# A recurrence on five engines: a small sigmoid ahead of the first pass, and two waits in another order

## The chip, the cores and the metric

The kernel runs on one core of a Trainium2 chip. The core has TensorE (matmuls, written into the accumulators called banks), VectorE (elementwise work), ScalarE (activation functions from tables), GpSimd and SyncE (here it issues transfers). Each engine works through its own queue of instructions in order and is tied to the others by semaphores alone. The metric is the time of one execution on the device in microseconds (us); lower is better. In the profile the engines are called PE (PEld for its weight loads), DVE, ACT, POOL and SP.

## The reference

Two metaformer blocks, one after the other, on an array of 256 x 64 tokens of 128 channels. Each has a triangle-like mixing layer and a token layer; the token layer of the first is a mixture of eight experts, that of the second a recurrent cell. The change touches only the recurrent cell, which the reference computes over one sequence of all 16,384 tokens:

```python
xi, xg, xo = xt @ U_i + b_i, xt @ U_c + b_c, xt @ U_o + b_o     # xf is computed too
def step(carry, xs):
    h, c = carry
    i_t = sigmoid(xi_t + h @ V_i);  f_t = sigmoid(xf_t + h @ V_f)
    g_t = tanh(xg_t + h @ V_c);     o_t = sigmoid(xo_t + h @ V_o)
    c_new = h * c + i_t * g_t
    h_new = o_t * tanh(c_new)
    return (h_new, c_new), h_new
```

`f_t` is not used by `c_new`, so the kernel leaves the f gate out.

## The kernel before

The program is a sequence of phases with a barrier of all engines between most of them: projections and sums of the first mixing layer, dispatch and experts, the second mixing layer, then `recur` (the cell) and `finish` (transposing the states back, adding them to the tokens and storing them). `combine`, the phase ahead of `recur`, ends with preparing the cell's weights `u_w` (for the input) and `v_w` (for the state).

`recur` cuts the sequence into 256 chunks of 64 steps and runs all chunks side by side, as 256 columns. The first pass, `warm`, starts every chunk from zero, only to find the states at the chunks' ends. The second, `main`, starts each chunk from the end of its left neighbour and stores every state. Then VectorE compares the ends with the starts; a third pass, `more`, runs only where some chunk has not settled. In the profiled execution it did not run.

A step is done in two halves of 128 columns, s=0 and s=1, so that one half's work can lie beside the other's. For one half, in order:

- TensorE (`finish` inside `Pass.tensor`, line 1710) adds three matmuls of the state `h` to the banks, in which `prime` (line 1701) has already put the input's part for all columns. For s=1 it first waits for the state and for ScalarE's reading of half 0.
- ScalarE (`Pass.scalar`) takes a sigmoid of two gates (line 1742, 128x256) and of the third (line 1744), and later the tanh of `c` (line 1746).
- VectorE (`Pass.vector`, `stage`) forms `ig` (line 1763), the new `c` (line 1765), then, in `forget`, the product of `h` and `c` for the next half (line 1755), and, once the tanh is there, the new state `h` (line 1774), which signals `stepped`.
- GpSimd (`Pass.gpsimd`, line 1791), in the second pass only, waits for `stepped` and copies the state from `h` to the array of all states. It signals `saved`; VectorE, before writing a place of `h` again, waits that the copy made four half-steps earlier is done.

Semaphores are wrapped in `Flow`: `open` adds the depth once at the start, `done` attaches an increment to an instruction, `ready` and `free` wait. Where an instruction must wait for two semaphores, the kernel places an increment of a semaphore named `paced` behind them, a separate instruction that can carry waits; nobody waits for `paced` itself. The `read` semaphore (depth 4) lets TensorE write the banks: ScalarE opens it once for each of the three passes at the start of its block, and TensorE's first `prime` waits for the first pass's.

The passes' loops run eight steps per iteration. TensorE and VectorE run seven iterations and then the last eight steps written out; ScalarE and GpSimd run eight iterations. Loads of ScalarE's function table are not in the source: the compiler puts them where a block of instructions needs a table that may not be there. The cell's sigmoid and tanh share one table.

Of the kernel before, what the change touches and what calls it, by code (L numbers as in the profile page):

```python
# [12 lines left out]
ACT = mybir.ActivationFunctionType  # L13
# [1053 lines left out]
class TurnTokens:  # L1067
# [19 lines left out]
    def vector(self, dve):  # L1087
        def stats(n, u):
            self.complete.ready(dve, n)
            dve.sem_inc(self.norm.paced, 1)  # L1090
            self.norm.stats(dve, self.group(n), n, u)
        return [(stats, 6), (lambda n, u: self.norm.apply(dve, self.group(n), n, u), 8)]
# [579 lines left out]
class Pass:  # L1672
# [76 lines left out]
    def vector(self, dve, base, base_h):  # L1749
        cell = self.cell  # L1750

        def forget(k, par, s):

            self.stepped.ready(dve, base_h + (k * HALVES + s))
            dve.tensor_tensor(cell.hc[:, s, :], cell.h[:, 1 - par, s, :], cell.c[:, s, :], ALU.mult).then_inc(self.links, 1)

        def stage(k, par, last):

            for s in range(HALVES):
                n = base + (k * HALVES + s)  # L1760
                g, i, o = (cell.open[:, s, gate, :] for gate in range(3))
                self.opened.ready(dve, n)
                dve.scalar_tensor_tensor(cell.ig[:, s, :], g, -0.5, i, ALU.add, ALU.mult).then_inc(self.links, 1)
                dve.wait_ge(self.links, n * 2 + 2)
                self.carried.done(dve.tensor_tensor(cell.c[:, s, :], cell.hc[:, s, :], cell.ig[:, s, :], ALU.add))  # L1765
                if s == 0:
                    forget(k, par, 1)
                elif not last:
                    forget(k + 1, 1 - par, 0)
                self.bounded.ready(dve, n)  # L1770
                if self.stores:
                    self.saved.free(dve, n)
                    dve.sem_inc(cell.paced, 1)
                self.stepped.done(dve.tensor_tensor(cell.h[:, par, s, :], o, cell.g[:, s, :], ALU.mult))  # L1774

        forget(0, 0, 0)
        with dve.Fori(self.first // UNROLL, STEPS // UNROLL - 1) as i:
            for u in range(UNROLL):
                stage(i * UNROLL + u - self.first if self.first else i * UNROLL + u, u % 2, False)
        for step in range(STEPS - UNROLL, STEPS):  # L1780
            stage(step - self.first, step % 2, step == STEPS - 1)
# [155 lines left out]
def recur(nc, chip):  # L1937

    with chip.phase("cell"):
        cell = Cell(chip)  # L1940
        zeroed = chip.sem("zeroed")
        warm = Pass(cell, "warm", STEPS - WARM, False)
        main = Pass(cell, "main", 0, True)
        more = Pass(cell, "more", 0, True)
        per, per_h = STEPS * HALVES, (STEPS + 1) * HALVES

        def rounds(eng, run, skipped=None):

            with eng.If(cell.flag_value(eng, 0) < P):
                run(0)  # L1950
                with eng.If(cell.flag_value(eng, 1) < P):
                    with eng.Fori(1, CHUNKS - 2) as t:
                        with eng.If(cell.flag_value(eng, t) < P):
                            run(t)
                        with eng.Else():
                            if skipped is not None:
                                skipped()
                            else:
                                eng.sem_inc(cell.paced, 1)
                        eng.sem_inc(cell.paced, 1)  # L1960
                    eng.sem_inc(cell.paced, 1)
                eng.sem_inc(cell.paced, 1)

        with nc.Block() as block:
            @block.gpsimd
            def _(pool):
                main.saved.open(pool)
                more.saved.open(pool)
                main.gpsimd(pool, 0, 0)
                rounds(pool, lambda t: more.gpsimd(pool, t * per, t * per_h))  # L1970

            @block.vector
            def _(dve):
                dve.memset(cell.ones, 1.0).then_inc(zeroed, 1)  # L1974
                warm.begin(dve, True, 0)
                warm.vector(dve, 0, 0)
                cell.chain.at(dve, 0)
                warm.stepped.ready(dve, (WARM + 1) * HALVES - 1)
                main.begin(dve, False, 0)
                main.vector(dve, 0, 0)  # L1980
                main.stepped.ready(dve, per_h - 1)
                cell.compare(dve, main, 0)
                main.saved.ready(dve, per - 1)

                def again(t):
                    cell.chain.at(dve, t * (2 + cell.TEST_LINKS) + (2 + cell.TEST_LINKS))
                    more.begin(dve, False, t * per_h)
                    more.vector(dve, t * per, t * per_h)
                    more.stepped.ready(dve, t * per_h + (per_h - 1))
                    cell.compare(dve, more, t + 1)  # L1990
                    more.saved.ready(dve, t * per + (per - 1))
                    dve.sem_inc(cell.paced, 1)

                rounds(dve, again, skipped=lambda: dve.sem_inc(cell.flagged, 1))

            @block.scalar
            def _(act):
                for run in (warm, main, more):
                    run.read.open(act)
                warm.scalar(act, 0)  # L2000
                main.scalar(act, 0)
                rounds(act, lambda t: more.scalar(act, t * per))

            @block.tensor
            def _(pe):
                pe.wait_ge(zeroed, 1)
                warm.tensor(pe, 0, 0)
                main.tensor(pe, 0, 0)
                cell.count(pe, 0)

                def again(t):
                    more.tensor(pe, t * per, t * per_h)
                    cell.count(pe, t + 1)
                rounds(pe, again)
# [116 lines left out]
```

## Time and profile before

| | us |
|---|---|
| median of three runs | 2243.78 |
| the three runs | 2243.34, 2243.78, 2256.92 |
| span of the profiled execution | 2252.9 |
| its busy time: PE, DVE, ACT, POOL | 1768.2, 1463.0, 1255.6, 1185.7 |

The profile is of one execution. Its span runs from its first to its last instruction and is the one time given of that execution; no time of its own is listed beside the span. It lies 9.1 us above the median of the runs and 4.0 below the slowest of them. All times of rows are counted from the span's start. The recurrence fills the stretch from 1838 to 2215 us: the first pass to about 2026, the second from 2027 to 2210, then the comparison. A busy share is read with care here, since every engine waits for another within each step; the timeline, which lists instructions in order of time with what ended the idle time before them, is the view to read.

### The profile page before, as it was taken

What the parts mean: (1) busy time and instruction counts of PE and PEld (TensorE: products, weight loads), DVE (VectorE), ACT (ScalarE), POOL (GpSimd) and SP (SyncE); (2) the same over time, 40 slices, a digit from 0 to 9 for tenths busy, and PEclk for the clock granted to TensorE, in tenths of its full rate; (3) what the DMA queues carried; (4) which work ended last, traced back from release to release, by engine and by line L of the source; (5) the groups of instructions that cost most, each with busy time, mean ns of one, the idle gap of its engine ahead of it and who ended that gap; (6) DMA issues with size and microseconds to landing.
All of it is one profiled execution on the core that took longest, in us unless ns stands there. A gap on an engine that the chain in (4) does not pass through costs nothing. (4 is left out here: it accounts for less than half of the span.)

```text
span 2252.9 us, 48349 instructions
## 1 busy us (share of the span) xinstructions
PE 1768.2 (78%) x11055; PEld 1519.2 (67%) x11055; DVE 1463.0 (65%) x6046; ACT 1255.6 (56%) x3198; POOL 1185.7 (53%) x1844
## 2 busy tenths in 40 slices
PE   6967798896655540899999998477866579999995
PEld 5956688884443340799999998345864357878884
DVE  6965899966876651344444443798238977777776
ACT  5765999953443320556656655344446656655554
POOL 5865777740577777355555555788546520002220
PEclk9989999985555555899999999688986879999998
DMA  4021444422222144322222221773752100000004
GB/s 155 0 76 50 126 121 122 122 62 67 67 81 81 53 137 91 83 75 74 75 78 75 76 77 36 228 224 112 147 123 61 51 1 0 0 0 0 0 0 150
DMA packets 247581, 177.99 MB, mean 79 GB/s; under 512 B 93415, under 2 KB 213541, under 8 KB 247468
## 3 DMA queue, kind: packets, MB, share of 16 engines
q1 hardware_dynamic: 230060, 142.71, 23.6%
q0 software_dynamic: 17408, 34.00, 4.6%
q8 instruction: 43, 0.70, 0.1%
q14 instruction: 70, 0.57, 0.1%
HBM read 123.76 MB, written 54.97 MB: 79 GB/s over the span
## 5 line engine op out<-in xcount | busy, mean ns | idle before, releaser
L1597 POOL DMA_INDIRECT choices<-y,small x288 | 286.1, 993 | 220.5 <-ACT y L1627 150.2
L1279 POOL DMA_INDIRECT sorted_tokens<-work x256 | 249.6, 975 | 138.2 <-issue 77.5
L1660 PEld LDWEIGHTS banks<-w,hidden 128*128 128x128 f32 x2304 | 268.1, 192 | 5.5
L1660 PE MATMUL banks<-w,hidden 128*128 128x128 f32 x2304 | 268.5, 275 | 0.0
L1710 PEld LDWEIGHTS banks<-small 128*128 128x128 f32 x1536 | 193.2, 191 | 62.1 <-issue 32.2
L1710 PE MATMUL banks<-small 128*128 128x128 f32 x1536 | 225.3, 283 | 11.8 <-ACT small L1744 8.6
L1791 POOL COPY work_again<-small 128x128 f32 x128 | 38.3, 299 | 349.5 <-DVE small L1774 349.5
L388 PE MATMUL banks<-ident,small 128*128 128x128 f32 x640 | 119.6, 305 | 121.7 <-ACT small L375 77.4
L1701 PE MATMUL banks<-ab_tiles,small 128*128 (+1 forms) x768 | 210.2, 384 | 1.0 <-DVE small L1974 1.0
L1627 ACT ACTIVATE y<-y,small 128x128 f32<-128x128 f32 x288 | 92.3, 391 | 196.3 <-DVE y L1568 196.3
L375 ACT ACTIVATE small<-small 128x128 f32<-128x128 f32 x384 | 161.7, 483 | 32.4 <-POOL small L352 31.2
L388 PEld LDWEIGHTS banks<-ident,small 128*128 128x128 f32 x640 | 77.7, 158 | 149.7 <-issue 67.9
L1621 ACT ACTIVATE hidden<-banks,ab_tiles 128x512 f32<-128x512 f32 x288 | 174.3, 684 | 0.3 <-PE banks L1649 0.2
L1568 DVE TENSOR_TENSOR y<-banks,ab_tiles 128x512 f32<-128x512 f32 x72 | 49.8, 692 | 186.7 <-PE banks L1660 183.8
L349 POOL TENSOR_TENSOR small<-small 128x4 f32<-128x4 f32 x160 | 165.9, 1037 | 0.0
L1746 ACT ACTIVATE small<-small 128x128 f32<-128x128 f32 x256 | 79.2, 309 | 142.8 <-DVE small L1765 142.8
L643 PE MATMUL banks<-small 128*128 128x128 f32 x1024 | 142.6, 283 | 0.0
L1701 PEld LDWEIGHTS banks<-ab_tiles,small 128*128 128x128 f32 x768 | 127.9, 193 | 9.2 <-DVE small L1974 2.2
L388 PE MATMUL banks<-ident,work 128*128 128x128 f32 x320 | 66.6, 346 | 82.0 <-ACT work L375 61.9
L643 PEld LDWEIGHTS banks<-small 128*128 128x128 f32 x1024 | 124.7, 192 | 4.3 <-issue 0.2
L1649 PE MATMUL banks<-z_hi,w_hi 128*128 128x512 f32 x288 | 119.0, 413 | 0.0
L403 ACT ACTIVATE small<-banks 128x512 f32<-128x512 f32 (+1 forms) x192 | 97.3, 507 | 38.0 <-PE banks L388 37.9
(267 smaller groups left out, 4562.7 us busy)
## 6 DMA issues: line engine op xcount, KB each, us to landing
small<-L_conv_protein_pair SPq DMA_DIRECT2D x128, 256.0 KB
rows<-sorted_tokens SPq DMA_DIRECT2D x72, 262.0 KB, 2.8
ab_tiles<-choices SPq DMA_DIRECT2D x32, 512.0 KB, 3.9
work_again<-L_conv_protein_pair SPq DMA_DIRECT2D x32, 512.0 KB, 7.5
x_tiles<-x SPq DMA_DIRECT2D x32, 256.0 KB, 3.7
work<-x SPq DMA_DIRECT2D x32, 256.0 KB, 2.8
after_mixture<-x_tiles SPq DMA_DIRECT2D x32, 256.0 KB, 2.2
work_again<-after_mixture SPq DMA_DIRECT2D x32, 256.0 KB, 2.7
```

The source lines that it names most:

```text
L349: self.scaled.done(pool.tensor_tensor(self.r[:, u, :], self.var[:, u, :], self.mhalf, ALU.pow))
L375: last = act.activation(self.zn[:, u, t, :], src[:, t, :], ACT.Identity, bias=self.shift[:, u, t:t + 1], scale=self.r[:, u, t:t + 1])
L388: last = pe.transpose(self.chip.banks[:, self.banks[u % 2], k * P:(k + 1) * P], src, self.chip.ident[:, :])
L403: self.kept.done(act.activation(out, self.chip.banks[:, self.banks[u % 2], 0:cols], ACT.Identity, bias=1.0))
L643: last = pe.matmul(out[:, t * P:(t + 1) * P], self.norm.zt[:, u % 2, t * P:(t + 1) * P], self.lin.w, start=True, stop=True)
L1279: pool.indirect_dma_start(out=self.sorted, out_offset=bass.IndirectOffsetOnAxis(ap=where[:, u // BATCH, u % BATCH * G + t, k:k + 1], axis= ...
L1597: pool.indirect_dma_start(out=self.out, out_offset=bass.IndirectOffsetOnAxis(ap=where[:, u, t:t + 1], axis=0), in_=y[:, u % 4, t, :], in_o ...
L1621: bent.done(act.activation(hidden[:, u % 2, h, :], chip.bank(h), ACT.Gelu, bias=bias[:, u % 4, h:h + 1]))
L1649: last = pe.matmul(chip.bank(h), w1[a][:, u % 2, h * P:(h + 1) * P], z[b][:, u % 2, :], start=n == 0, stop=n == 2)
L1660: last = pe.matmul(out[:, t * P:(t + 1) * P], hidden[:, u % 2, h, t * P:(t + 1) * P], w2[:, u % 2, h * P:(h + 1) * P], start=h == 0 and t ...
L1701: pe.matmul(cell.sums(par, g), cell.u_w[:, g, :], x, start=g != 1, stop=True, skip_group_check=True)
L1710: last = pe.matmul(cell.sums(par, g)[:, s, :], cell.v_w[:, g, :], cell.h[:, 1 - par, s, :], start=False, stop=True, skip_group_check=True)
```

## The change

The diff, whole:

```diff
@@ Pass.vector, stage @@
-                self.bounded.ready(dve, n)
                 if self.stores:
                     self.saved.free(dve, n)
                     dve.sem_inc(cell.paced, 1)
+                self.bounded.ready(dve, n)
                 self.stepped.done(dve.tensor_tensor(cell.h[:, par, s, :], o, cell.g[:, s, :], ALU.mult))
@@ recur, ScalarE's block @@
             def _(act):
+                act.wait_ge(zeroed, 1)
+                act.activation(cell.met, cell.ones, ACT.Sigmoid)
                 for run in (warm, main, more):
                     run.read.open(act)
                 warm.scalar(act, 0)
```

`stores` is true for the second pass (and `more`), so the first pass's VectorE program is unchanged. `cell.met` is written again by the comparison before anyone reads it; `zeroed` is the signal of the memset of `cell.ones` (line 1974).

ScalarE's queue at the start of the recurrence, with what each instruction waits for in brackets (names of semaphores begin with the phase, `cell`, and the pass); increments such as the three `open` are not listed and stand between the barrier's branch, or the new activation, and the branch of line 1689, which enters the loop. Before:

```order
L1996 UNCONDITIONAL_BRANCH [waits barrier_Pool_Activation_PE_DVE_SP_release]
L1689 UNCONDITIONAL_BRANCH
L1689 ISA
L1742 ACT_TABLE_LOAD
L1742 ACTIVATE small<-banks 128x256 [waits cell_warm_summed]
L60 REGISTER_ALU
L1744 ACTIVATE small<-banks 128x128 [waits cell_warm_summed]
```

With the change:

```order
L1996 UNCONDITIONAL_BRANCH [waits barrier_Pool_Activation_PE_DVE_SP_release]
L1999 ACT_TABLE_LOAD
L1999 ACTIVATE small<-small 128x1 [waits cell_zeroed]
L1689 UNCONDITIONAL_BRANCH
L1689 ISA
L1742 ACTIVATE small<-banks 128x256 [waits cell_warm_summed]
L60 REGISTER_ALU
L1744 ACTIVATE small<-banks 128x128 [waits cell_warm_summed]
```

The table load has left the loop's body for the place ahead of the loop, and with the new activation it now stands ahead of the three `open` increments.

TensorE's queue at the same place, the same before and after (its branch's line number aside): the first matmul waits for the first pass's `read`, which ScalarE opens, and for the memset.

```order
L2006 UNCONDITIONAL_BRANCH [waits barrier_Pool_Activation_PE_DVE_SP_release]
L1701 MATMUL banks<-ab_tiles,small 128x256 [waits cell_warm_read,cell_zeroed]
L1701 MATMUL banks<-ab_tiles,small 128x256 x2
L1730 UNCONDITIONAL_BRANCH
L1730 ISA
L1710 MATMUL banks<-small 128x128 [waits cell_warm_stepped]
```

VectorE's queue in the second pass's loop, one half-step, as a difference (`bounded` is the tanh's signal, `saved` the copy's):

```order
 L60 REGISTER_ALU
 L1755 TENSOR_TENSOR small<-small 128x128 [waits cell_main_stepped]
-L1774 TENSOR_TENSOR small<-small 128x128 [waits cell_main_bounded,cell_main_saved]
+L1774 TENSOR_TENSOR small<-small 128x128 [waits cell_main_saved,cell_main_bounded]
 L1763 SCALAR_TENSOR_TENSOR small<-small 128x128 [waits cell_main_opened]
 L1764 ISA
```

The listing gives the waits of an unlisted increment to the instruction behind it. Before, the increment of `paced` carried both waits and line 1774 none; now the increment carries the wait for `saved` alone, and line 1774 itself the wait for `bounded`. It is so for all 128 half-steps of the pass.

## Rows read from the trace of the kernel before

**Rows 1.** Table loads of line 1742: durations (min/median/max), first and last start.

```profile
L1742 ACT ACT_TABLE_LOAD  x8: 1283/1283/1283, 1838.8 to 2003.2; - x8
```

**Rows 2.** Groups by line, 1838:2027, then 2027:2211: busy, mean ns | idle before, releaser.

```profile
L1774 DVE TENSOR_TENSOR small<-small 128x128 f32<-128x128 f32 x128 | 37.4, 292 | 22.5 <-ACT small L1746 22.5
...
L1774 DVE TENSOR_TENSOR small<-small 128x128 f32<-128x128 f32 x128 | 37.4, 292 | 40.6 <-ACT small L1746 40.6
```

**Rows 3.** Timeline, first pass: start, duration, engine, instruction [idle before <- releaser].

```profile
1892.07 0.28 DVE L1755 TENSOR_TENSOR small<-small 128x128 f32<-128x128 f32 x1
...
1892.19 0.31 ACT L1746 ACTIVATE small<-small 128x128 f32<-128x128 f32 x1 [0.51 <-DVE small L1765]
...
1892.53 0.29 DVE L1774 TENSOR_TENSOR small<-small 128x128 f32<-128x128 f32 x1 [0.17 <-ACT small L1746]
...
1893.80 0.29 DVE L1774 TENSOR_TENSOR small<-small 128x128 f32<-128x128 f32 x1 [0.17 <-ACT small L1746]
...
1894.21 0.29 DVE L1763 SCALAR_TENSOR_TENSOR small<-small 128x128 f32<-128x128 f32 x1
...
1894.54 0.29 DVE L1765 TENSOR_TENSOR small<-small 128x128 f32<-128x128 f32 x1
...
1894.87 0.31 ACT L1746 ACTIVATE small<-small 128x128 f32<-128x128 f32 x1 [0.52 <-DVE small L1765]
```

**Rows 4.** Timeline, second pass: tanh and state of half 1, the next tanh.

```profile
2078.99 0.31 ACT L1746 ACTIVATE small<-small 128x128 f32<-128x128 f32 x1 [0.54 <-DVE small L1765]
...
2079.47 0.29 DVE L1774 TENSOR_TENSOR small<-small 128x128 f32<-128x128 f32 x1 [0.32 <-ACT small L1746]
...
2081.81 0.31 ACT L1746 ACTIVATE small<-small 128x128 f32<-128x128 f32 x1 [0.54 <-DVE small L1765]
```

**Rows 5.** By stretch, last steps: us, PE, PEld, DVE, ACT, POOL busy, PEclk, DMA, GB/s.

```profile
2188.88:2210.08 21.20, 19.16 (x123) 15.81 (x121) 15.73 (x60) 11.72 (x45) 4.40 (x15) 1.00 0.00 0
2005.95:2025.88 19.93, 19.33 (x130) 16.66 (x128) 15.84 (x60) 12.07 (x45) 0.00 (x0) 1.00 0.00 1
```

**Rows 6.** Timeline of ScalarE, first pass: a loop head, and a sigmoid within.

```profile
1887.99 0.31 ACT L1746 ACTIVATE small<-small 128x128 f32<-128x128 f32 x1 [0.52 <-DVE small L1765]
1888.41 1.28 ACT L1742 ACT_TABLE_LOAD   x1
1889.71 0.38 ACT L1742 ACTIVATE small<-banks 128x256 f32<-128x256 f32 x1
...
1892.40 0.37 ACT L1742 ACTIVATE small<-banks 128x256 f32<-128x256 f32 x1
```

**Rows 7.** Timeline of ScalarE, second pass: a loop head.

```profile
2073.22 0.31 ACT L1746 ACTIVATE small<-small 128x128 f32<-128x128 f32 x1 [0.54 <-DVE small L1765]
...
2073.64 0.38 ACT L1742 ACTIVATE small<-banks 128x256 f32<-128x256 f32 x1
```

**Rows 8.** Timeline, the recurrence's start.

```profile
1838.51 0.06 DVE L1974 MEMSET small<- 128x1 f32 x1 [0.34 <-PEq L992]
1838.62 2.21 PEld L1701 LDWEIGHTS banks<-ab_tiles,small 128*128 128x128 f32 x6 [2.19 <-DVE small L1974]
...
1838.82 1.28 ACT L1742 ACT_TABLE_LOAD   x1 [3.46 <-PEq L992]
```

**Rows 9.** By stretch, from the recurrence's start (columns as in rows 5).

```profile
1838.60:1843.90 5.30, 5.27 (x15) 4.48 (x16) 2.08 (x9) 2.25 (x4) 0.00 (x0) 0.50 0.00 0
```

**Rows 10.** Timeline, second pass: copies of GpSimd beside VectorE's products.

```profile
2074.11 0.29 DVE L1763 SCALAR_TENSOR_TENSOR small<-small 128x128 f32<-128x128 f32 x1
2074.17 0.38 POOL L1791 COPY work_again<-small 128x128 f32 x1 [1.13 <-DVE small L1774]
...
2079.94 0.29 POOL L1791 COPY work_again<-small 128x128 f32 x1 [1.13 <-DVE small L1774]
...
2080.00 0.38 DVE L1765 TENSOR_TENSOR small<-small 128x128 f32<-128x128 f32 x1
```

## The prediction

> **What bounds the kernel now.** The chain of work that ended last covers only the closing transposes and is no help here, so I went to the recurrence by its place in time. Its table-load row [rows 1] puts the first pass from 1838.6 us on. The groups of instructions for that pass and for the second one come next [rows 2]: the product that writes the state (line 1774) is idle 22.5 us before its 128 executions in the first pass and 40.6 us in the second, both times for the tanh of line 1746. That is (40.6 - 22.5) / 128 = 0.14 us more per half-step, with the same arithmetic. The timeline then shows which half it matters for. No engine has work in hand here; a step is a ring of dependent instructions. For the second half (s=1) the ring is tanh, state, three matmuls, first sigmoid, two VectorE products, tanh. In the first pass one turn takes 1894.87 - 1892.19 = 2.68 us, of which tanh start to state start is 0.34 [rows 3]. In the second pass the turn takes 2081.81 - 2078.99 = 2.82, and that one gap is 0.48 [rows 4]. Everything else in the turn is 2.34 us in both. So the second pass is bound by this ring and pays the extra 0.14 in full on every step. The view by stretches agrees: the unrolled last steps, 15 half-steps each and free of loads, take 19.93 us in the first pass and 21.20 in the second, both at full granted clock [rows 5]: 1.27 us over 7.5 steps, 0.17 a step.
>
> **The first edit: eight loads become one.** The table-load row counts eight loads of 1283 ns, one per iteration of the first pass's loop [rows 1]. The timeline at the head of the third iteration shows what one costs [rows 6]: the tanh starts at 1887.99, the load at 1888.41, and the sigmoid follows the load at 1889.71, 1.72 us behind the tanh; within an iteration that distance is 0.21 (1892.19 to 1892.40) [rows 3, 6]. The head thus costs 1.51 us. Not all of it is the load: the second pass has no load, and at its loop head the sigmoid still starts 0.42 behind the tanh (2073.22 to 2073.64) [rows 7], 0.21 more than usual. That part I keep. What goes is 1889.71 - 1888.41 = 1.30 us at seven heads: 7 x 1.30 = 9.1 us. The lower bound is the bare loads, 7 x 1.283 = 9.0; the upper one the whole head, 7 x 1.51 = 10.6. Nothing else covers these loads: TensorE and VectorE both stand still behind the sigmoid.
>
> **Its price at the start.** The eighth load, the first in time, is hidden today: it begins at 1838.82 while TensorE, released by the memset of the ones at 1838.51, has been loading weights since 1838.62 [rows 8]. TensorE's first matmul also waits for the first pass's `read` semaphore, which ScalarE opens. Today that increment stands ahead of the load; in the changed program it stands behind load and small sigmoid, as the rows of ScalarE's and TensorE's program in the section on the change show. So TensorE now starts after the load. The load begins between 1838.51 (when VectorE passes the barrier) and 1838.82, so it ends between 1839.79 and 1840.10. The 128x1 sigmoid is not in the trace; below it is bounded by nothing (the increment need not wait for its end), above by a 128x128 tanh, 0.31 us [rows 3]. The increments and the hop to TensorE cost from 0.1 (memset start to weight load) to 0.31 (memset start to today's load, the increments lying between) [rows 8]. TensorE then starts between 1839.9 and 1840.7, 1.3 to 2.1 us late; I take 1.6, nearer to the lower end as no row makes an increment wait for an activation. This start is on the path: in the stretch from 1838.60 to 1843.90 TensorE is busy 5.27 of 5.30 us at a granted clock of 0.50, its lower level of 1.2 GHz [rows 9]. If the clock rises at the same moment as before, half the delay is won back (0.8); if it rises later, some more steps run slowly, which I bound at 3.4. Price: +1.6, from +0.8 to +3.4. The wait for the ones costs nothing, since the memset is over long before the load.
>
> **The second edit: the gap in the second pass.** A separate VectorE instruction, the increment of `paced`, carried the waits for tanh and copy, and the product followed it bare. After the change the increment waits for the copy alone and the product itself waits for the tanh, as in the first pass. The copy it waits for is that of four half-steps earlier, so this wait is over when reached; what was behind it in VectorE's queue is only the product. The increment now runs in the idle time ahead of the tanh's end. That cover is just wide enough: the product of line 1755 lasts 0.28 and VectorE then idles 0.17 before the state in the first pass [rows 3], against 0.14 for the increment. Then the gap falls from 0.48 to 0.34 and the turn from 2.82 to 2.68: 64 x 0.14 = 9.0 us. If the increment were only half covered, or not at all, the gain would be 4.5 or nothing; the upper bound is the rate of the unrolled steps, 64 x 0.17 = 10.9. Because the first pass shows the very form that results, I take 9.0.
>
> GpSimd's copies move with the state. Today one starts 0.47 us behind the state's start (2079.47 to 2079.94) [rows 4, 10]. Set into the first pass's rhythm, the copy of half 0 would start at 1893.80 + 0.47 = 1894.27, between the two products of half 1 at 1894.21 and 1894.54 [rows 3], 0.06 behind the first. The rows show what such nearness does: a product that starts 0.06 behind a copy (2079.94 and 2080.00) takes 0.38 in place of 0.29; a copy that starts 0.06 behind a product (2074.11 and 2074.17) takes 0.38 itself and the product its usual 0.29 [rows 10]. VectorE would be first, so GpSimd pays and nobody waits for it. If the order flipped, 64 x 0.09 = 5.8 us would be lost.
>
> On this overlap the Trainium skill, page "SBUF — State Buffer", section "Who interferes with whom", speaks against the change: a VectorE instruction with two SBUF inputs and a GpSimd one that reads SBUF lock each other out, and the later one waits until the first has finished. This trace does not bear that out: the product 0.06 behind a copy of 0.29 would then last 0.52, and took 0.38. By the rule the sum would be about zero (rival C); by the rows it stands.
>
> **Sum.** -9.1 + 1.6 - 9.0 = -16.5 us, 0.7%. The profiled execution has a span of 2252.9 us, 9.1 above the median of the runs and 4.0 below their slowest; nothing in the change depends on where that surplus lies, so I take the difference off the median: 2243.8 - 16.5 = 2227.3 us.
>
> **Rivals.** (A) As summed: 2227.3. With its own bounds from -10.6 + 0.8 - 10.9 = -20.7 to -9.0 + 3.4 - 4.5 = -10.1, it reaches from 2223.1 to 2233.7. Chance 0.60.
> (B) The second pass keeps most of its time, because the increment is as dear ahead of the tanh, or because copies and products collide in the wrong order. For it: the cover is only as wide as the increment. Against: 0.17 idle and an instruction that waits for nothing. With no gain there, -9.1 + 1.6 = -7.5: 2236.3; with the flipped order alone, -10.7: 2233.1. Chance 0.24.
> (C) Whole instructions lock each other out: the copy at 1894.27 waits for the first product's end at 1894.50, runs 0.29 to 1894.79, and the second product, due at 1894.54, is 0.25 late on every step: 64 x 0.25 = 16 us, so -16.5 + 16 = about 2243. The 0.38 of [rows 10] speaks against it. Chance 0.04.
> (D) Slower: TensorE, idle 1.6 us longer before the first pass, stays at its lower clock far into it. In the last steps of the second pass weight loads are busy 15.81 us of 21.20 [rows 5]; at half clock 31.6, so 10.4 per 7.5 steps or 1.4 a step. It decides from 16.5 / 1.4 = 12 steps on; 20 steps would give 2243.8 - 16.5 + 28 = 2255. Against: in this trace the clock was at full for the last steps of that pass, after every idle gap of the loads [rows 5]. Chance 0.04.
> (E) The load comes back in the loop, or the change does not reach the hardware as listed: +1.6 - 9.0 gives 2236.4. The program's rows say otherwise. Chance 0.02.
> The last 0.06 is for gains beyond A's bounds and luck of the runs, which spread by 13.6 us.
>
> **How the numbers follow.** About 1% is what a measurement of this kernel can tell from no change: 22.4 us, so below 2221.4 or above 2266.2. Faster needs more than all of A's upper bounds together: 0.06. Slower needs D at its worst or slow luck: 0.03. Within 1%: 0.91. The range reaches from a little below A's best end, 2222, to past B, 2240; C, D and the luck lie outside.
>
> **What would show it.** One table load in the profile, near 1838.6, and no gap of 1.3 us at the heads of the first pass. First weight load of line 1701 about 1.6 us later after the barrier. Idle time before line 1774 in the second pass down from 40.6 to about 22 us, tanh to state 0.34, a turn of 2.68. Line 1765 back from 0.38 and 0.32 toward 0.29, and some copies longer, near 0.38. Wrong would be: the gap staying above 0.40, first products of a half at 0.38, a granted clock of 0.50 beyond the first step, or a load under line 1742.

## The result, and the profile after

The changed kernel takes 2233.01 us (median of 7 runs, 2229.90 to 2239.31). The kernel before, timed beside it and together with the runs shown earlier, takes 2256.92 us (median of 7, 2243.34 to 2258.86). The ratio is 0.9927, 95% interval 0.9904 to 0.9950. It is not the quotient of the two medians, which is 0.9894: the runs before lie in two groups, three near 2243.5 us and four near 2258, and their median falls into the upper one. The kernel is faster by 0.7%, which is small, but 1 lies clear of the interval. Timed once more (run e9 below), the ratio was 0.9916, 0.9902 to 0.9930. The sizes of the parts are read from the traces, which are finer.

The place to look is the recurrence. I cut it into three stretches in each trace: from the memset of the ones to the third state, which holds the rise of TensorE's clock; from there to the last state of the first pass; and from there to the last state of the second pass. The view by stretches, first for the kernel before (columns as in [rows 5]):

```profile
1838.51:1847.86 9.35, 9.23 (x40) 8.06 (x41) 4.22 (x17) 3.86 (x10) 0.00 (x0) 0.67 0.00 1
1847.86:2025.88 178.02, 168.14 (x1120) 144.73 (x1119) 133.35 (x500) 110.34 (x382) 0.00 (x0) 1.00 0.00 0
2025.88:2210.08 184.20, 180.76 (x1147) 147.88 (x1146) 137.38 (x518) 103.69 (x384) 37.86 (x127) 1.00 0.00 0
```

and after, with the last steps of each pass, which answer to [rows 5], below:

```profile
1838.44:1846.58 8.14, 7.89 (x40) 7.06 (x41) 4.23 (x17) 4.00 (x11) 0.00 (x0) 0.79 0.00 1
1846.58:2015.69 169.11, 168.19 (x1120) 144.76 (x1119) 133.51 (x500) 101.47 (x375) 0.00 (x0) 1.00 0.00 0
2015.69:2192.26 176.57, 173.12 (x1147) 148.34 (x1146) 140.21 (x517) 103.40 (x384) 42.73 (x127) 1.00 0.00 0
1995.76:2015.69 19.93, 19.33 (x130) 16.65 (x128) 15.84 (x60) 12.09 (x45) 0.00 (x0) 1.00 0.01 1
2172.20:2192.26 20.06, 18.25 (x123) 15.71 (x121) 16.02 (x59) 11.92 (x45) 4.88 (x15) 1.00 0.00 1
```

The first pass loses 178.02 - 169.11 = 8.91 us behind its start, the second 184.20 - 176.57 = 7.63. The last steps of the first pass are unchanged at 19.93 us, as they must be; those of the second come down from 21.20 [rows 5] to 20.06. The start is 1.21 us shorter, but at a granted clock of 0.79 in place of 0.67 (PEclk, the third column from the right); the experiments show that this is not the change. ScalarE's busy time in the first pass falls by 8.87 us, close to seven loads of 1.28.

The table load, as in [rows 1]:

```profile
L1999 ACT ACT_TABLE_LOAD  x1: 1283/1283/1283, 1838.4 to 1838.4; - x1
```

VectorE's wait for the tanh, as in [rows 2]; the state's group in the first pass, then three groups of the second:

```profile
L1774 DVE TENSOR_TENSOR small<-small 128x128 f32<-128x128 f32 x128 | 37.4, 292 | 22.3 <-ACT small L1746 22.3
...
L1763 DVE SCALAR_TENSOR_TENSOR small<-small 128x128 f32<-128x128 f32 x128 | 38.9, 304 | 9.5 <-ACT small L1742 3.7
L1765 DVE TENSOR_TENSOR small<-small 128x128 f32<-128x128 f32 x128 | 38.0, 297 | 4.4
L1774 DVE TENSOR_TENSOR small<-small 128x128 f32<-128x128 f32 x128 | 37.4, 292 | 22.4 <-ACT small L1746 22.4
```

One load is left, and the second pass idles 22.4 us before the state in place of 40.6. The timeline of the second pass shows, from 2069.52 on, one turn of half 1, and in it and ahead of it what GpSimd's copies now meet:

```profile
2066.04 0.29 POOL L1791 COPY work_again<-small 128x128 f32 x1 [0.97 <-DVE small L1774]
2066.05 0.43 DVE L1763 SCALAR_TENSOR_TENSOR small<-small 128x128 f32<-128x128 f32 x1 [0.17 <-ACT small L1742]
...
2069.52 0.31 ACT L1746 ACTIVATE small<-small 128x128 f32<-128x128 f32 x1 [0.52 <-DVE small L1765]
...
2069.86 0.29 DVE L1774 TENSOR_TENSOR small<-small 128x128 f32<-128x128 f32 x1 [0.17 <-ACT small L1746]
...
2071.55 0.29 DVE L1763 SCALAR_TENSOR_TENSOR small<-small 128x128 f32<-128x128 f32 x1
2071.60 0.40 POOL L1791 COPY work_again<-small 128x128 f32 x1 [0.97 <-DVE small L1774]
...
2072.20 0.31 ACT L1746 ACTIVATE small<-small 128x128 f32<-128x128 f32 x1 [0.51 <-DVE small L1765]
```

The gap from tanh to state is 0.34 and the turn, from one tanh of half 1 to the next, 2.68, as forecast. The copy of half 0 comes 0.05 us behind the first product of half 1 and takes 0.40. But the two are so close that the order flips where the loop's head disturbs it: at 2066.04, in the second step of an iteration, the copy was first and the product took 0.43. Thirteen of the 128 products of line 1763 took 0.37 to 0.43: seven of half 0 in the first step of an iteration, five of half 1 in the second, and one in the pass's first step. The group's busy time is 38.9 us in place of 37.4 without such meetings (e5 below).

The start, where the prediction expected TensorE to be late, as in [rows 8]:

```profile
1838.37 1.28 ACT L1999 ACT_TABLE_LOAD   x1 [1.89 <-PEq L992]
1838.44 0.06 DVE L1974 MEMSET small<- 128x1 f32 x1 [0.34 <-PEq L992]
...
1838.66 1.44 PEld L1701 LDWEIGHTS banks<-ab_tiles,small 128*128 128x128 f32 x6 [1.77 <-DVE small L1974]
...
1839.66 0.20 ACT L1999 ACTIVATE small<-small 128x1 f32<-128x1 f32 x1
```

TensorE loads its first weights at 1838.66, 0.22 us behind the memset's start and a full microsecond ahead of the load's end. So the increments that stand behind load and sigmoid in ScalarE's queue were through before the load was done.

### The profile page after: what moved, and what is told of

Its sections match the earlier page's. It is cut to its first block and busy times, and to the rows that moved or that the text cites. A ratio compares the mean times of both kernels' runs of the same rounds, so it can differ in the third digit from the quotient of the medians.

```text
span 2234.6 us, 48343 instructions
## 1 busy us (share of the span) xinstructions
PE 1758.2 (79%) x11055; PEld 1518.8 (68%) x11055; DVE 1464.2 (66%) x6046; ACT 1247.5 (56%) x3192; POOL 1192.3 (53%) x1844
## 5 line engine op out<-in xcount | busy, mean ns | idle before, releaser
L1710 PE MATMUL banks<-small 128*128 128x128 f32 x1536 | 220.0, 280 | 3.1 <-DVE small L1807 1.4
L1791 POOL COPY work_again<-small 128x128 f32 x128 | 43.2, 337 | 325.7 <-DVE small L1774 325.7
L643 PE MATMUL banks<-small 128*128 128x128 f32 x1024 | 142.9, 283 | 0.0
```

Of the source, the lines that this page charges most:

```text
L643: last = pe.matmul(out[:, t * P:(t + 1) * P], self.norm.zt[:, u % 2, t * P:(t + 1) * P], self.lin.w, start=True, stop=True)
L1710: last = pe.matmul(cell.sums(par, g)[:, s, :], cell.v_w[:, g, :], cell.h[:, 1 - par, s, :], start=False, stop=True, skip_group_check=True)
```

## The experiments

Lengths of the three stretches in us, and the granted clock of the start. The parts ahead of the recurrence are the same program everywhere, yet the recurrence began anywhere from 1828.41 to 1844.17 us in these executions. So a single run's total says little here, and the stretches say much: e2's one run, 2246.34 us, was no faster than the 2246.02 of the kernel before beside it, though its second pass is 7.6 us shorter. The diffs show only the lines that change; e1, e2 and e6 start from the kernel before, the others from the changed one.

| kernel | start (clock) | rest of first pass | second pass |
|---|---|---|---|
| before | 9.35 (0.67) | 178.02 | 184.20 |
| changed | 8.14 (0.79) | 169.11 | 176.57 |
| e1, sigmoid alone | 6.50 (1.00) | 169.09 | 184.25 |
| e2, waits alone | 8.04 (0.79) | 178.04 | 176.60 |
| e3, increments first | 8.03 (0.79) | 169.10 | 176.58 |
| e4, late start | 9.18 (0.81) | 169.08 | 176.66 |
| e9, changed, again | 8.15 (0.79) | 169.06 | 176.86 |

### e1 and e2: each edit alone

```diff
e1:  +act.wait_ge(zeroed, 1)
     +act.activation(cell.met, cell.ones, ACT.Sigmoid)
e2:  -self.bounded.ready(dve, n)
      if self.stores:
          self.saved.free(dve, n)
          dve.sem_inc(cell.paced, 1)
     +self.bounded.ready(dve, n)
```

> The first edit alone. Measured in the trace: first pass, from the memset of the ones to the last state of the pass (187.4 us before, 177.3 with the whole change), and second pass, from there to its last state (184.2 before, 176.6 with the change). Theory A (the edits act apart, each on its own pass): first pass 177.3 within 0.8, second pass 184.2 within 0.3. Theory B (the second pass gains because it starts in another rhythm or clock, not by its wait): second pass below 180.

> The second edit alone. Theory A (the edits act apart): first pass 187.4 within 0.8 with eight loads, second pass 176.6 within 0.8, gap from tanh to state 0.34. Theory B (the second pass owes its gain to the first edit): second pass 184.

The view by stretches of the sigmoid alone:

```profile
1831.53:1838.03 6.50, 6.22 (x40) 5.71 (x41) 4.23 (x17) 3.89 (x11) 0.00 (x0) 1.00 0.01 4
1838.03:2007.12 169.09, 168.16 (x1120) 144.71 (x1119) 133.46 (x499) 101.36 (x375) 0.00 (x0) 1.00 0.00 0
2007.12:2191.37 184.25, 180.81 (x1147) 147.87 (x1146) 137.43 (x517) 103.69 (x384) 37.85 (x127) 1.00 0.00 0
```

and of the waits alone:

```profile
1838.85:1846.89 8.04, 7.92 (x40) 7.07 (x41) 4.24 (x18) 3.86 (x10) 0.00 (x0) 0.79 0.00 1
1846.89:2024.93 178.04, 168.17 (x1120) 144.75 (x1118) 133.41 (x499) 110.43 (x382) 0.00 (x0) 1.00 0.00 0
2024.93:2201.53 176.60, 173.15 (x1147) 148.38 (x1146) 140.21 (x518) 103.39 (x384) 42.75 (x127) 1.00 0.00 0
```

Theory A holds: behind its start each pass has its full gain from its own edit and nothing from the other, to within 0.05 us. Whole, the first pass of e1 is 6.50 + 169.09 = 175.6 us, outside the 177.3 within 0.8 that I had written, and that of e2 186.1 in place of 187.4, outside too: the start moved both. The reason is in the column PEclk. In e1 the recurrence began under full clock and its start took 6.50 us; in e2, whose start is the program of before to the instruction, it took 8.04 under 0.79, where the run before had 9.35 under 0.67. With the whole change it was 8.14 under 0.79 in one execution and 9.24 under 0.68 in another (e10 below). So the start's length goes with the clock that the execution happens to bring along, over a range of 2.9 us.

### e3 and e4: what the start costs

In e4 `loaded` is a new semaphore, whose declaration is left out here.

```diff
e3:  +for run in (warm, main, more):
     +    run.read.open(act)
      act.wait_ge(zeroed, 1)
      act.activation(cell.met, cell.ones, ACT.Sigmoid)
     -for run in (warm, main, more):
     -    run.read.open(act)
e4:  -act.activation(cell.met, cell.ones, ACT.Sigmoid)
     +act.activation(cell.met, cell.ones, ACT.Sigmoid).then_inc(loaded, 1)
     -pe.wait_ge(zeroed, 1)
     +pe.wait_ge(loaded, 1)
```

> The whole change, with ScalarE's three increments ahead of the new sigmoid and its load instead of behind them. Theory P (the step of the prediction: TensorE's start is held by the load and sigmoid): first weight load 1.2 to 2 us sooner after the barrier than with the change. Theory Q (ScalarE's queue passes the increments on while the load runs): first weight load at most 0.15 us sooner after the memset (0.22 behind it with the change, 0.11 before), first pass 177.3 within 0.8.

> The whole change, and TensorE made to wait for the end of the new sigmoid, so that the late start of the prediction is there. By the trace with the change the sigmoid ends 1.42 us behind the memset's start, so TensorE starts about 1.3 us later. Theory P (the start is on the path and the clock rises about when it did): first pass longer by 0.8 to 1.6. Theory R (the clock rises a moment of its own, and that decides more than the start): first pass unchanged or longer by more than 2, with the length of the stretch at the lower clock to show it.

The timeline of the start with the increments first:

```profile
1841.52 0.06 DVE L1974 MEMSET small<- 128x1 f32 x1 [0.34 <-PEq L992]
1841.63 1.23 PEld L1701 LDWEIGHTS banks<-ab_tiles,small 128*128 128x128 f32 x6 [1.66 <-DVE small L1974]
...
1841.65 1.28 ACT L2001 ACT_TABLE_LOAD   x1 [2.20 <-PEq L992]
```

and with TensorE held until the sigmoid's end:

```profile
1830.87 1.28 ACT L2000 ACT_TABLE_LOAD   x1 [1.87 <-PEq L992]
1832.16 0.20 ACT L2000 ACTIVATE small<-small 128x1 f32<-128x1 f32 x1
1832.41 2.20 PEld L1701 LDWEIGHTS banks<-ab_tiles,small 128*128 128x128 f32 x6 [3.03 <-ACT small L2000]
```

Theory Q holds for e3: with the increments ahead of the load TensorE starts 0.11 us behind the memset in place of 0.22. That is all there is to win, and the start is 8.03 us against 8.14 at the same clock of 0.79. Theory P of e4 holds too: its memset starts at 1830.93, TensorE 1.48 us behind it, and the start takes 9.18, 1.04 us more than with the change, at a clock of 0.81. So a late start would have been on the path, at most of its length. It just did not happen: the bare increments did not wait for the load, the one attached to the sigmoid in e4 did.

The granted clock accounts for the 1.04 of 1.26 us. The first two lines are of the changed kernel, the third of e4:

```profile
1838.44:1839.50 1.06, 0.81 (x4) 0.76 (x5) 0.95 (x5) 1.06 (x1) 0.00 (x0) 1.00 0.00 0
1839.50:1842.91 3.41, 3.41 (x13) 2.97 (x12) 1.10 (x6) 1.15 (x5) 0.00 (x0) 0.50 0.00 0
1831.96:1835.37 3.41, 2.95 (x8) 2.39 (x9) 0.40 (x3) 0.39 (x2) 0.00 (x0) 0.50 0.00 0
```

In both, the lower level ends about 4.45 us behind the memset. Of the delay, 0.84 us (from 0.22 to 1.06 behind the memset) fell under full clock and 0.42 under half; 0.84 + 0.42 / 2 = 1.05.

### e5 and e6: the copies

```diff
-self.saved.done(pool.tensor_copy(cell.hs[:, bass.ds(step + s * STEPS, 1), :].rearrange("p a n -> p (a n)"),
-                                 cell.h[:, par, s, :]))
+pool.sem_inc(self.saved.sem, 1)
```

> The whole change with GpSimd's copies of the state left out of the second pass (the stored states are not written; GpSimd waits and signals as before). Theory A (the second pass fell short of the first pass's pace because copies meet VectorE's first product): second pass 175.3 within 0.4 in place of 176.6, every product of line 1763 at 0.29, no turn above the usual 2.68 except at loop heads. Theory B (the moved increment itself costs something): second pass stays at 176.6.

> The kernel before with GpSimd's copies left out in the same way. Theory A (the extra 0.14 of a turn is the increment between the tanh and the state): the gap from tanh to state stays at 0.48 and the second pass at 182 to 184 us. Theory B (the copies cause it, through the wait for them or through the ports): gap 0.34 and second pass near 176.

Second pass of the changed kernel without copies, by stretch:

```profile
2020.48:2195.90 175.42, 171.95 (x1147) 148.37 (x1146) 137.92 (x517) 103.95 (x384) 0.00 (x0) 1.00 0.00 0
```

its groups of VectorE:

```profile
L1763 DVE SCALAR_TENSOR_TENSOR small<-small 128x128 f32<-128x128 f32 x128 | 37.4, 292 | 10.6 <-ACT small L1742 2.8
L1774 DVE TENSOR_TENSOR small<-small 128x128 f32<-128x128 f32 x128 | 37.4, 292 | 22.4 <-ACT small L1746 22.4
```

the kernel before without copies, by stretch:

```profile
2030.65:2212.90 182.25, 178.96 (x1147) 147.72 (x1146) 133.34 (x517) 104.08 (x384) 0.00 (x0) 1.00 0.00 0
```

and its group of the state:

```profile
L1774 DVE TENSOR_TENSOR small<-small 128x128 f32<-128x128 f32 x128 | 37.4, 292 | 40.6 <-ACT small L1746 40.6
```

Both go by theory A. Without copies the changed kernel's second pass takes 175.42 us, and line 1763 is back at 37.4: the copies cost it 176.57 - 175.42 = 1.15 us. In the kernel before they cost 184.20 - 182.25 = 1.95, and the idle time before the state stays at 40.6 without them. So the long gap was the increment between the waits and the product, not the copy and not the wait for it. Between the two kernels without copies lie 6.83 us.

The tanh of half 1 shows where the pass gains. Before, one starts at 2073.22 [rows 7], the next two at

```profile
2076.16 0.31 ACT L1746 ACTIVATE small<-small 128x128 f32<-128x128 f32 x1 [0.55 <-DVE small L1765]
```

and 2078.99 [rows 4]: 2.94 us over a loop head and 2.83 for the turn behind it. With the change they start at

```profile
2061.06 0.31 ACT L1746 ACTIVATE small<-small 128x128 f32<-128x128 f32 x1 [0.51 <-DVE small L1765]
...
2063.97 0.31 ACT L1746 ACTIVATE small<-small 128x128 f32<-128x128 f32 x1 [0.51 <-DVE small L1765]
...
2066.84 0.31 ACT L1746 ACTIVATE small<-small 128x128 f32<-128x128 f32 x1 [0.65 <-DVE small L1765]
```

and 2069.52: 2.91 over the head, 2.87 behind it, where the product of 0.43 lies, and then 2.68. Means of all 63 turns of half 1 in the second pass, in us:

| turn | before | changed | e6, before without copies | e5, changed without copies |
|---|---|---|---|---|
| over a loop head (7) | 2.94 | 2.91 | 2.91 | 2.91 |
| the one behind it (7) | 2.83 | 2.83 | 2.81 | 2.68 |
| all others (49) | 2.83 | 2.68 | 2.80 | 2.68 |

So the 49 others gain 0.15 each, 7.35 of the 7.63 us. Over a head the turn is 2.91 with the long gap (e6) and with the short one (e5): there something other than the gap sets the pace, and no run separates what. The turns behind a head lose their gain to the copies. The equal remainders of 2.34 us in [rows 3] and [rows 4] are in part chance: the one of the second pass holds a stretched product of line 1765 (0.32 in half 1), and without copies a turn of that kernel takes 2.80.

### e7 and e8: the same order on TensorE

TensorE's matmuls of half 1 also stand behind an increment with a late wait. These runs, on top of the change, move the wait for the state onto the matmul; e7 also lets only the third matmul wait for the reading of the third gate. The diff is that of e7; e8 keeps `self.read` ahead of the increment and lacks the last two lines.

```diff
-self.stepped.ready(pe, base_h + (k * HALVES + s))
 if s > 0:
-    self.read.ready(pe, base + (k * HALVES + (s - 1)))
+    self.opened.ready(pe, base + (k * HALVES + (s - 1)))
     pe.sem_inc(cell.paced_pe, 1)
+self.stepped.ready(pe, base_h + (k * HALVES + s))
 for g in range(len(GATES)):
+    if s > 0 and g == 2:
+        self.read.ready(pe, base + (k * HALVES + (s - 1)))
```

> The whole change, and TensorE's waits for half 1 put apart: the increment ahead of its matmuls waits only for the first sigmoid of half 0, the first matmul itself for the state, and only the third matmul, which writes the other bank, for the third gate's reading. In the first pass TensorE now loads weights 0.23 us behind the state's end of half 1 and 0.11 behind the third sigmoid's end of half 0. If either wait is on the ring, both cases gain: turn from 2.68 to about 2.54 (then ScalarE, free 0.21 behind the tanh of half 0, is next), first pass and second pass 8 to 9 us shorter each. If neither is: no change, 177.3 and 176.6.

> As the run before, but the increment still waits for the third gate's reading, ahead of all three matmuls; only the state's wait is moved to the first matmul. Theory S (the state's end, seen through a separate increment, sets TensorE's start): 8 to 9 us less in each pass, as in the run before. Theory T (the third sigmoid's reading sets it, 0.11 ahead of the weight load): first pass 177.3 and second 176.6, unchanged within 0.8.

e7 by stretch, the rest of the first pass and the second:

```profile
1850.03:2017.45 167.42, 166.94 (x1120) 148.55 (x1118) 133.32 (x499) 101.02 (x375) 0.00 (x0) 1.00 0.00 0
2017.45:2194.81 177.36, 173.91 (x1147) 152.69 (x1146) 141.72 (x518) 100.82 (x384) 37.94 (x127) 1.00 0.00 0
```

and its timeline in the first pass:

```profile
1907.34 1.03 PE L1701 MATMUL banks<-ab_tiles,small 128*128 x4
...
1907.62 0.29 DVE L1776 TENSOR_TENSOR small<-small 128x128 f32<-128x128 f32 x1 [0.17 <-ACT small L1748]
...
1907.99 0.85 PEld L1712 LDWEIGHTS banks<-small 128*128 128x128 f32 x6
1908.21 0.83 PE L1712 MATMUL banks<-small 128*128 128x128 f32 x6
```

e8 by stretch:

```profile
1836.55:2006.90 170.35, 168.42 (x1120) 145.12 (x1119) 133.34 (x500) 101.49 (x375) 0.00 (x0) 1.00 0.00 0
2006.90:2184.36 177.46, 173.06 (x1147) 147.95 (x1146) 140.13 (x517) 103.91 (x384) 43.12 (x127) 1.00 0.00 0
```

Neither written outcome came whole. In e7 the first pass gained 1.7 us, not 8 to 9, and the second lost 0.8; e8 lost 1.2 and 0.9. The loss of e8 lies at the loop heads: over one, a turn takes 3.08 us in the first pass and 3.16 in the second, in place of 2.92 and 2.91, while the turns within an iteration stay at 2.68, as theory T has it. In e7 these alternate between 2.64 and 2.67 in the first pass. The trace of e7 shows a place where the gain may have gone: the weights are loaded 0.08 us behind the state's end (1907.91 to 1907.99), but the matmul comes 0.22 later still, at 1908.21. TensorE's own matmuls for the next input (line 1701) run from 1907.34 to about 1908.37 by the trace's modelled ends. So the wait may have lain beside TensorE's own work; this is read from one step and not tested. In the second pass of e7, VectorE's busy time is 141.72 us against 140.21 with the change and the copies' is back to 37.94 from 42.73: here the products, not the copies, lose. Through most of that pass turns of 2.55, the forecast pace, alternate with turns of 2.87, in which a product starts behind a copy. Moving the state's wait alone (e8) left the turn as it was, and moving the reading's too (e7) shortened it. That points to the reading as the wait that ends last; a run that moves it alone is missing, so it is not shown.

### e9 and e10: timed again, and longer loops

e9 is the changed kernel; e10 adds

```diff
-UNROLL = 8
+UNROLL = 16
```

> The changed kernel once more, timed beside the kernel before. Theory A (the change is worth what the recurrence shows, 8.9 us at the heads and 7.6 in the second pass, 16.4 with the start): ratio between 0.991 and 0.994. Theory B (part of the measured gain came from the stages ahead of the recurrence, which lie at other times in each execution): ratio off by more than 0.003 from 0.9927. Recurrence, memset to last state: 353.8 within 1.3.

> The whole change with sixteen steps per loop iteration in place of eight, so each pass has three loop heads on the path in place of seven. Theory A (what is left of a head, 0.24 us in the first pass and 0.22 in the second, is the loop's own): first pass without its start 1.0 us shorter (168.1 in place of 169.1), second pass 0.9 to 1.7 shorter (175 to 175.7). Theory B (it belongs to something that comes every eighth step, not to the loop): both unchanged within 0.2. The ratio to the kernel before would be about 0.001 lower than with the change, less than can be told.

e9: 2231.16 us (median of 7) against 2247.16 (median of 9), ratio 0.9916, interval 0.9902 to 0.9930. Theory A names that range, and the recurrence took 354.07 us. e10: 2228.34 us (median of 6), ratio 0.9908, interval 0.9894 to 0.9921. By stretch:

```profile
1844.17:1853.41 9.24, 8.98 (x40) 7.85 (x41) 4.23 (x17) 4.00 (x11) 0.00 (x0) 0.68 0.00 1
1853.41:2021.32 167.91, 167.19 (x1120) 144.81 (x1119) 133.41 (x499) 100.88 (x375) 0.00 (x0) 1.00 0.00 1
2021.32:2196.14 174.82, 171.60 (x1147) 148.29 (x1146) 139.32 (x518) 102.92 (x384) 42.84 (x127) 1.00 0.00 1
```

Four loop heads fewer in each pass take 169.11 - 167.91 = 1.2 us off the first pass and 1.75 off the second, each a little more than theory A names, and far from the nothing of theory B. What the change leaves of a head is the loop's own: over a head a turn of the first pass takes 2.92 us in place of 2.68, and four times 0.24 is 1.0 of the 1.2. In the second pass the flips become fewer too, six long products of line 1763 in place of thirteen. e10 has the shortest recurrence behind its start of all the kernels that compute everything, though the two ratios' intervals overlap.

## Why the prediction was right or wrong, point by point

**The difference came out, in part by luck.** The forecast was -16.5 us; the ratio 0.9927 is -16.4 on 2250 us, with an interval from -11.3 to -21.6, and the parts as measured give -8.9 - 7.6 + 0.1 = -16.4. Two steps failed by almost the same amount in opposite directions: the start cost 1.5 us less than forecast, and the second pass gained 1.4 less. What the forecast made of its number, that it would not be told from no change, failed as well (the chances, below).

**The seven loads: right.** Forecast -9.1, measured -8.91 in the trace after and -8.93 in e1: 1.27 us a head, the load itself. The split of the head into the load and the loop's own 0.21 held; the upper bound of 10.6, the whole head, was excluded by it. The Trainium skill, page "ScalarE: Activation LUTs", section "What ACT_TABLE_LOAD costs", gives about 1283 ns for a load, which agrees with the trace, and about 1380 ns more of draining for a switch to a different set, 2.66 us in all. The loads at the seven heads bring back the set that is already there, and a head cost 1.51 us with the loop's own part in it; the price of a switch no run here shows.

**The start: wrong, the step "So TensorE now starts after the load".** I read the order of a queue as the order of completion. The increments behind ScalarE's load, not attached to any work, were passed on while it ran: TensorE came 0.11 us later (e3), not 1.3 to 2.1. The price was 0.1 and not +1.6, below the lower end of +0.8. That a late start would be paid held in e4: 1.04 us for 1.26 of delay. That half of it would be won back did not, though the clock rose at the same moment, since two thirds of the delay fell under full clock.

**The second pass: the mechanism right, the term "64 x 0.14 = 9.0 us" too large.** The gap fell from 0.48 to 0.34 and the idle time from 40.6 to 22.4, as written. The pass gained 7.6. The step that failed is that the pass "pays the extra 0.14 in full on every step". On 49 of 63 turns it did, and they gave 7.35 us. The seven turns over a loop head fell by 0.03 only, as the gap does not set their pace, and the seven behind a head not at all, as the copies, which I took as costless afterwards, delay a product there. That is rival B's flipped order, at thirteen half-steps of 128 and not at one in each turn. Elsewhere the forecast of the overlap held: line 1765 came back to 0.30 us, and the copies took the stretch, 0.40. In all the copies cost 1.15 us, against 1.95 before.

**The lock rule of rival C: not borne out.** A product 0.01 us behind a copy of 0.29 took 0.43. By the Trainium skill, page "SBUF — State Buffer", section "Who interferes with whom", the later of two such instructions waits until the earlier has finished; it would then have taken 0.57, so the trace does not agree.

**The slow clock of rival D: not seen.** Behind the start the granted clock is 1.00 in both passes, before and after.

**The level: wrong by the step "I take the difference off the median".** The median then shown, 2243.8, belonged to the faster of the executions: the kernel before has since run between 2243.1 and 2258.9 us, with medians of 2256.9 and 2247.2. Much of such a spread can lie ahead of the recurrence, whose beginning moved by 16 us between traces of programs that are the same up to there; why the runs of the kernel before fall into two groups is left open. 2233.0 lies in the range from 2222 to 2240, but 5.7 above the forecast.

**The chances: wrong, the step "About 1% is what a measurement of this kernel can tell from no change".** It was too coarse: the interval is 0.23% to each side, and a gain of 0.7% stands clear of it. I put 0.91 on within 1%, where the ratio lies; but as a statement that no change would be seen it was wrong, since the kernel is faster.

## What to carry to other kernels

Where one instruction needs two semaphores and a separate instruction carries one of the waits, let that one carry the wait that is over early, and the working instruction itself the one that ends last; here this was 0.14 us per wait, paid in the turns that the wait bounds and in no others. Look first whether that wait is on the ring: the same order on TensorE made both passes longer (e8). A table load that a compiler puts at a loop's head is paid on every iteration if nothing covers it, even if the table is already there; here one small activation ahead of the loop removed all but the first. A queue's order need not be the order in which its work is done: to price a wait behind a long instruction, ask whether the signal hangs on that work.

## What the runs showed that I had not expected

ScalarE passed bare increments on during a table load: they stood behind it in the queue and were seen by TensorE about 1 us before it ended. And a copy of GpSimd and a product of VectorE, 0.29 us each when alone, disturbed each other only when they started within about 0.15 us in these traces: the later one is stretched, by 0.14 us when the starts are 0.01 apart (0.43), by 0.11 at 0.05 (0.40), by 0.09 at 0.06 (0.38), by 0.01 to 0.02 at 0.13 (0.30 to 0.31), and not at all at 0.16. The later one was the product at 0.01 and 0.13 and the copy at 0.05; at 0.06 [rows 10] show both.
